# Layer norm applies on VectorE: the reciprocal root as a broadcast tensor in place of a per-partition scalar

## The edit

Both applies compute (x - mean) * root. Before, mean and root are both per-partition scalars. After, the mean is still a per-partition scalar, and the root is a second tensor operand: the same one column, read as 128 elements with a broadcast. Order, waits, signals and outputs are as before.

```diff
-                    nc.vector.tensor_scalar(g_in[:, 0:U], x_all[:, at(n), :], ln_mv[:, LN2, 0:1], ln_pow[:, LN2:LN2 + 1], ALU.subtract,
-                                            ALU.mult).then_inc(xn_vec, 1)
+                    nc.vector.scalar_tensor_tensor(g_in[:, 0:U], x_all[:, at(n), :], ln_mv[:, LN2, 0:1],
+                                                   ln_pow[:, LN2:LN2 + 1].broadcast_to((P, U)), ALU.subtract, ALU.mult).then_inc(xn_vec, 1)
...
-                    nc.vector.tensor_scalar(q_f[:, o, :], x_all[:, at(n), :], ln_mv[:, LN1, 0:1], ln1_rstd[:, :],
-                                            ALU.subtract, ALU.mult).then_inc(q_vec, 1)
+                    nc.vector.scalar_tensor_tensor(q_f[:, o, :], x_all[:, at(n), :], ln_mv[:, LN1, 0:1],
+                                                   ln1_rstd[:, :].broadcast_to((P, U)), ALU.subtract, ALU.mult).then_inc(q_vec, 1)
```

## The program it belongs to

```python
# x: (32, 128, 128); ctx: (32, 128, 256); seq_len: (32, 1); 16 heads of 8; w_gate, w_up: (352, 128); w_down: (128, 352)
x = x + xattn(ctx, layernorm(x), key_bias, seq_len)   # k, v = halves of ctx; softmax over 128 keys
x = x + ffn(layernorm(x), w_gate, w_up, w_down)
# layernorm: (x - mean) / sqrt(var + 1e-5), over the last axis
# ffn: fq(silu(fq(x) @ fq(w_gate).T) * (fq(x) @ fq(w_up).T)) @ fq(w_down).T
# fq: FP4 quantize and dequantize in blocks of 16 along the last axis, by the block's largest magnitude
```

## The kernel as it stood

| | |
|---|---|
| time, median of 3 runs | 319.56 us (318.16 to 320.51) |
| span of the profiled execution | 318.1 us |
| VectorE (DVE) busy | 278.0 us, 87% |
| TensorE (PE) busy | 252.4 us, 79% |
| ScalarE (ACT) busy | 237.5 us, 75% |
| GpSimd (POOL) busy | 231.5 us, 73% |
| from 90 to 280 us: VectorE, GpSimd busy | 188.56 us, 152.69 us of 190 us |
| first norm's apply (`q_f`), 32 times | 26.5 us, mean 828 ns |

### One profiled run, no edit

How to read it: one execution, slowest core, us unless ns; L and a number is a source line. 1 busy time by engine, 2 the same in 40 slices (tenths; PEclk the granted TensorE clock), 3 DMA queues, 4 the chain that set the end, 5 groups by cost and what they waited for, 6 DMA issues and landing times. The chain is left out here.

```text
span 318.1 us, 10192 instructions
## 1 busy us (share of the span) xinstructions
PE 252.4 (79%) x3565; PEld 182.0 (57%) x3565; DVE 278.0 (87%) x736; ACT 237.5 (75%) x426; POOL 231.5 (73%) x451
## 2 busy tenths in 40 slices
PE   5667686778888888888888888888888888986663
PEld 5656564556666556555556655556665656663442
DVE  4167848999999999999999999999999999988751
ACT  2147488998888888888888888888888898873230
POOL 3846757888888888888888888888888888556331
PEclk9899899999999999999999999999999999999775
DMA  5992000000000000000000000000000000000000
GB/s 146 309 341 71 3 2 1 2 2 3 2 20 0 19 0 16 0 16 0 16 0 16 0 16 0 16 0 16 0 0 16 0 16 1 18 19 0 16 19 16
DMA packets 11555, 9.20 MB, mean 29 GB/s; under 512 B 720, under 2 KB 10768, under 8 KB 11536
## 3 DMA queue, kind: packets, MB, share of 16 engines
q1 hardware_dynamic: 11536, 8.95, 9.3%
HBM read 6.85 MB, written 2.10 MB: 28 GB/s over the span
## 5 line engine op out<-in xcount | busy, mean ns | idle before, releaser
L429 ACT ACTIVATE q_rows<-rows_ps 128x1024 bf16<-128x1024 bf16 x32 | 32.8, 1024 | 42.9 <-PE rows_ps L757 42.9
L757 PE MATMUL rows_ps<-ident_b,q_split 128*128 128x128 bf16 x512 | 40.1, 222 | 15.2 <-POOL q_split L417 10.4
L757 PEld LDWEIGHTS rows_ps<-ident_b,q_split 128*128 128x128 bf16 x512 | 30.0, 99 | 32.7 <-POOL q_split L417 15.4
L766 PE MATMUL s_ps<-k_rows,q_rows 51*128 51x128 bf16 x512 | 25.6, 220 | 26.0 <-DVE neg_max L718 25.6
L718 DVE TENSOR_REDUCE neg_max<-s_ps 128x8 f32<-128x1024 f32 x32 | 38.7, 1210 | 4.7 <-PE s_ps L766 4.7
L358 POOL TENSOR_TENSOR g_scaled<-g_in,g_inv 128x480 f32<-128x480 f32 x34 | 34.2, 1005 | 11.1 <-DVE g_inv L567 9.9
L400 POOL TENSOR_TENSOR gq<-g_grid,g_scale 128x480 f32<-128x480 bf16 x34 | 36.2, 1065 | 8.1 <-DVE g_grid L575 8.1
L603 DVE TENSOR_REDUCE neg_max<-s_ps 128x8 f32<-128x1024 f32 x32 | 38.9, 1216 | 0.2 <-PE s_ps L766 0.2
L766 PEld LDWEIGHTS s_ps<-k_rows,q_rows 51*128 51x128 bf16 x512 | 14.8, 94 | 37.0 <-DVE neg_max L718 32.7
L429 ACT ACTIVATE k_rows<-rows_ps 128x1024 bf16<-128x1024 bf16 x32 | 32.8, 1025 | 3.7 <-PE rows_ps L757 3.7
L775 PE MATMUL o_ps<-probs,v_pad 128*32 128x128 f32 x1024 | 34.6, 276 | 0.5 <-ACT probs L441 0.4
(11 more groups left out here) (96 smaller groups left out, 651.9 us busy)
## 6 DMA issues: line engine op xcount, KB each, us to landing
kv_all<-in_ctx_dram SPq DMA_DIRECT2D x1, 3072.0 KB, 20.1
out_dram<-x_all SPq DMA_DIRECT2D x16, 128.0 KB, 1.8
kv_all<-in_ctx_dram SPq DMA_DIRECT2D x1, 768.0 KB, 8.0
x_all<-in_x_dram SPq DMA_DIRECT2D x1, 384.0 KB, 6.2
kv_all<-in_ctx_dram SPq DMA_DIRECT2D x1, 256.0 KB, 3.5
w_raw<-in_L_ffn_w_down_dram SPq DMA_DIRECT2D x1, 176.0 KB, 4.5
x_all<-in_x_dram SPq DMA_DIRECT2D x1, 128.0 KB, 2.1
w_raw<-in_L_ffn_w_gate_dram SPq DMA_DIRECT2D x1, 128.0 KB, 3.2
```

Source lines behind the costliest of these rows:

```text
L429: return nc.scalar.activation(o, i, ACT.Copy)
L757: last = nc.tensor.transpose(rows_ps[:, i, :], src[:, 2 * i:2 * i + 2].rearrange("p h s d -> p (h s d)"), ident_b[:, :])
L766: last = nc.tensor.matmul(dst[:, e, i, :], rows_l[at, c * PC + i, :], rows_r[at, c * PC + i, :], start=True, stop=True)
```

## Timing with the edit

The kernel now needs 0.86% more time.

The changed kernel takes 323.11 us (322.66 to 323.18, 4 runs) against 319.4 us for the kernel before, run beside it: a ratio of 1.0086 with a 95% interval of 1.0054 to 1.0118. By that ratio it is slower by 0.9%; the two medians are 3.7 us apart, which is 1.2%. Its profiled execution has a span of 321.1 us, that of the kernel before 318.1 us.

The account below looks back on a forecast made before the run. VectorE was taken to bound the steady part. An added 0.06 us a step, possibly up to 0.06 us more, over 32 steps gave 2 to 4 us at most and a forecast of 321.5 us, range 317 to 327 us.

Parts of the forecast that it names:

- the likeliest case: Whole kernel: time within 1% of the kernel before, chance 0.53, against 0.15 for faster and 0.32 for slower by over 1%.
- the new form doesn't escape the wait: Later apply of each step: a two-input instruction also waits for GpSimd's multiply, so about 0.7 us of waiting stays.
- The 0.06 us behind the wait: Later apply of each step: ends 0.15 us after GpSimd's multiply instead of 0.09, adding 0.06 us a step.
- alone the new form is no worse: Either apply without a wait: about 0.27 us for 128 elements at 1.08 ns each, against 0.34 us for the old form.
- hold the multiply out 0.06 us longer: Earlier apply of each step: if it also keeps GpSimd's multiply out longer, up to 0.06 us more a step.
- the ends of the kernel lose less: Steps at the kernel's ends: neither apply waits there, so the loss is less than elsewhere; no size given.
- The slower case: Each step: multiply beats the earlier apply, both run behind it, about 0.2 us more; slower by over 1% had chance 0.32.
- the forecast's 32 steps of 0.06 us: All steps: 0.06 us each, with up to 0.06 us more, makes 2 to 4 us at most over 32 steps.

## Review

### Why the prediction came out as it did

The prediction was 321.5 us in a range of 317 to 327 us, with the likeliest case within 1%. The kernel took 323.11 us against 319.4 us: 0.9% slower by the ratio of the runs, 1.2% by the medians, so that case held only narrowly. Direction and mechanism held; the loss was forecast at 1.9 us (over 319.56 us) and came out at 3.7 us. "The first norm's apply" is the one into `q_f`, the later of the two in a step; "the second norm's" is the one into `g_in`.

**The main cause.** The first norm's apply starts on VectorE while GpSimd's 1.10 us multiply into `gq` is running, and gets through only when the multiply is over. That was so with the per-partition scalar (1.03 us) and stays so with the broadcast tensor (1.09 us). Behind the wait the streaming of the 128 elements counts, and the new form does it at half the rate. VectorE is busy for 148.96 of 150 us in the steady part, so each step grows from 8.263 to 8.332 us. With the new form in this one instruction alone the step was 8.317 us and the kernel 2.0 us slower than before; with it in the second norm's apply alone the step was 8.257 us and the time unchanged (320.12 against 320.14 us). With the new form in both, but the first norm's apply made for 64 of its 128 elements, the step was 8.264 us: the loss of each steady step is the streaming of 64 more elements. Steps of this kind, with the like of them at the ends, make about 2 us of the loss; what lies beyond is told under "The size".

**That the new form doesn't escape the wait.** This was the step that decided the direction, and it held. It was read from one small two-input subtract that took 0.38 us, not its average of 187 ns, when it started inside a GpSimd copy. The Trainium skill says the same on the page "SBUF — State Buffer", section "Who interferes with whom": a VectorE instruction with two SBUF inputs contends with a GpSimd instruction that reads SBUF, because its second input comes through the shared read interface. By that rule the 0.7 us of waiting stays, and the trace agrees: 1.03 became 1.09 us and not 0.34. With the multiply moved to a place where GpSimd is idle during the apply, both forms took 0.34 us, so the other 0.7 us is there only while GpSimd is at work.

**The 0.06 us behind the wait.** The prediction put the new form's end 0.15 us behind the multiply's, against 0.09 us before, from 1.08 ns an element in other two-input instructions. The trace has 0.15 us (204.00 against 203.85). The Trainium skill's page "VectorE: DVE Perf Modes", section "Mode 2×_2P — use both read ports for one tensor", gives the reason for the half rate: an fp32 operation with one SBUF tensor can have both read ports stream halves of it, and one with two tensors can't. The run with the first norm's apply over 64 elements agrees with the half rate, with 1.02 us in the new form against 1.03 us for 128 elements in the old one; the ports themselves no trace shows.

**That alone the new form is no worse.** It held for the instruction in its place in the step: with the multiply moved away and GpSimd idle, 346 ns against 343 ns on average. The double rate of the old form hardly showed where nothing was waited for (0.02 to 0.03 us in two early steps, in the last section).

**That the second norm's apply, the earlier one in the step, might hold the multiply out 0.06 us longer.** This did not come in the steady part. The multiply starts 0.10 us behind that apply and takes 1.10 us in both kernels. Only in an early step, near 53 us, did it take 1.05 us in place of 1.00 us.

**That the ends of the kernel lose less, since neither apply waits there.** This failed. In the last four steps the second norm's apply is the one that waits for the multiply, 0.82 us before and 0.88 us after, so it loses the same 0.06 us. In the first four steps the first norm's apply waits for another GpSimd instruction, 0.43 us long, and ends 0.08 us behind it before and 0.14 us after: 0.43 us and 0.49 us. The timelines, before and after:

```profile
30.51 0.43 POOL L394 TENSOR_TENSOR k_split<-k_rest,k_split 128x128 bf16<-128x128 f32 x1
30.59 0.43 DVE L692 TENSOR_SCALAR q_f<-x_all,ln_mv,ln_rstd 128x128 f32<-128x128 f32 x1 [0.95 <-POOL ln_rstd L391]
...
274.84 0.82 DVE L685 TENSOR_SCALAR g_in<-x_all,ln_mv,ln_pow 128x128 f32<-128x128 f32 x1
```

```profile
31.15 0.43 POOL L394 TENSOR_TENSOR k_split<-k_rest,k_split 128x128 bf16<-128x128 f32 x1
31.23 0.49 DVE L692 SCALAR_TENSOR_TENSOR q_f<-x_all,ln_mv,ln_rstd 128x128 f32<-128x128 f32 x1 [0.94 <-POOL ln_rstd L391]
...
277.39 0.88 DVE L685 SCALAR_TENSOR_TENSOR g_in<-x_all,ln_mv,ln_pow 128x128 f32<-128x128 f32 x1
```

**The slower case, that the multiply wins against the second norm's apply so that both run behind it, for 0.2 us more a step.** It was the other way round. The kernel before had that order in four steps (near 68 us that apply took 1.13 us), and the change ended it: the apply takes 0.35 us there and the other one waits. The four steps from 60 to 94 us got 0.14 us shorter in all (32.82 in place of 32.96 us). What that order costs by itself is less than 0.2 us: with the new form in the second norm's apply alone, which ended it, those steps took 8.14 us on average in place of 8.24 us.

**The size.** What the traces place is 21 steps of the steady part at 0.07 us (1.5 us), about 0.06 us for each of the four last steps and the handful of early applies (0.6 us), less 0.14 us: about 2 us. That is near the forecast's 32 steps of 0.06 us, in part by luck: the four steps from 60 to 94 us lost nothing, and the last four, where the other apply waits as well, made up for them. The medians differ by more, 3.7 us, and 3.3 us when both kernels were run again. The excess goes with the granted TensorE clock. In 25 runs of the kernel before, those with a mean clock of 0.965 or more took 319.3 to 320.1 us, and the seven with 0.956 or less took 322.3 to 322.5 us, nearly as long as the changed kernel. A straight line through these 25 runs and the seven of the repeat gives 1.7 us for each 0.01 of clock; the eight runs of the changed kernel lie 1.9 us above that line on average. This is an estimate, and the runs were made at different times. The profiled executions at nearly one clock (0.966 before, 0.964 in the repeat) are 2.0 us apart. In the first profiled execution of the changed kernel a stretch at a lower clock lies at the start, where it is 1.0 us later than the kernel before by 94 us (0.2 us in the repeat). The windows view from 53 to 61 us, before, changed and changed again:

```profile
53.00:61.00 8.00, 6.62 (x111) 4.42 (x107) 7.77 (x21) 7.27 (x14) 7.50 (x14) 1.00 0.01 2
```

```profile
53.00:61.00 8.00, 7.45 (x100) 4.93 (x99) 7.07 (x20) 6.90 (x14) 6.75 (x14) 0.84 0.01 2
```

```profile
53.00:61.00 8.00, 6.59 (x106) 4.37 (x110) 7.77 (x23) 7.21 (x14) 7.50 (x15) 1.00 0.01 2
```

The step that takes up most of it, from one second norm's apply to the next, was 7.96, 8.52 and 8.03 us long. Whether the change itself makes such stretches more frequent, or they came by chance, no run shows; that much stays open.

### What to carry to other kernels

Before giving VectorE another form of an instruction, look at what GpSimd is doing when it starts. If the instruction's duration is several times that of the same shape elsewhere in the trace, and it ends just behind the GpSimd instruction, most of it is a wait. Here a form with a second SBUF operand didn't take the wait away. Moving the GpSimd instruction did, but its result then came late, and the move cost 71 us. Behind the wait the streaming rate showed in full, where without it it was hidden: the fp32 operation with per-partition scalars streamed at twice the rate of the one with a broadcast tensor. And when times differ by more than the steps explain, compare runs of the same granted clock first.

### What the runs showed that was not expected

The old form's double rate bought nothing when it followed close on another instruction with GpSimd idle: 343 ns against 346 ns for 128 elements, 0.25 against 0.26 us from one apply to the next. It bought 0.06 us where the instruction had been held up first. In between are two early steps in which VectorE had stood idle before the second norm's apply (before, then changed kernel):

```profile
40.99 0.35 DVE L685 TENSOR_SCALAR g_in<-x_all,ln_mv,ln_pow 128x128 f32<-128x128 f32 x1 [0.96 <-POOL ln_pow L384]
```

```profile
41.35 0.37 DVE L685 SCALAR_TENSOR_TENSOR g_in<-x_all,ln_mv,ln_pow 128x128 f32<-128x128 f32 x1 [0.95 <-POOL ln_pow L384]
```

There the new form took 0.02 us longer, and the next apply started 0.30 us behind it in place of 0.27 us. A short GpSimd instruction began 0.04 to 0.05 us behind it in both kernels, so whether this is a wait too is not shown.

Which engine got in first depended on the form. With the apply starting 0.04 or 0.05 us ahead of the multiply, the two-input form went ahead (0.34 us, and the multiply stretched to 1.16 us) and the scalar form was held for 1.13 us. The traces show that it happened in each of four steps, not why.

Moving GpSimd's multiply back in the step, from 0.10 us to 2.93 us behind the start of the second norm's apply, made the kernel 71 us slower. The groups by form of that kernel (old forms, 125 to 325 us; busy us, mean ns | idle us before them and what ended it) show a new wait of VectorE:

```profile
L566 DVE TENSOR_SCALAR g_scale<-g_inv 128x30 f32<-128x30 f32 x18 | 3.3, 182 | 32.3 <-POOL gq L417 32.3
```

VectorE can't overwrite the scales until the multiply has used them, and so idles 1.8 us a step; TensorE waits 2.4 us a step for the product. The mean granted TensorE clock fell with it. The windows view from 100 to 340 us of that kernel (length, then busy us of TensorE, its weight loads, VectorE, ScalarE and GpSimd, then the clock):

```profile
100.00:340.00 240.00, 187.45 (x2273) 135.26 (x2272) 171.99 (x478) 161.68 (x283) 152.89 (x283) 0.81 0.02 6
```

The mean is 0.81 of 2.4 GHz, a mix of the two levels, 2.4 and 1.2 GHz; it was 1.00 in the steady part of the kernel before. The one thing seen of TensorE ahead of it is that wait of 2.4 us in each step. Steps of this kernel with a mean clock of 0.84 took 10.6 to 10.7 us and one with 0.72 took 12.2 us. How much of the 71 us the clock made and how much the waits was not separated.
